# A sandwich layer's causal attention: diagonal key tiles first, and the epilogue pieces at other positions

## What was changed

Two things are changed in phase b. The key tiles of a strip are taken in another order: the two diagonal (masked) tiles first, then tiles 0 to 2s - 1. And the epilogue pieces get other fractions and another order; layer norms a and b of the second half move from the spill list, in the strip after next, to the main list of the next strip. `emit_S` and `emit_PV` now take a position and a tile; slots, banks and semaphores go by the position, the mask and V go by the tile. The diff, cut where only j was renamed:

```diff
-                main.append((0.40, outproj_h(0, 0)))
-                main.append((0.44, outproj_h(0, 1)))
-                main.append((0.48, outproj_h(1, 0)))
-                main.append((0.52, outproj_h(1, 1)))
-                main.append((0.54, lnattn_a(0)))
-                main.append((0.58, lnattn_b(0)))
-                main.append((0.78, ln2t_pe(0)))
-                main.append((0.84, xa_stage(0)))
-                main.append((0.87, ffn_h(0, 0)))
-                main.append((0.90, ffn_h(0, 1)))
-                main.append((0.93, lnffn_chain(0)))
-                spill.append((0.02, lnattn_a(1)))
-                spill.append((0.06, lnattn_b(1)))
+                main.append((0.20, outproj_h(0, 0)))
+                main.append((0.24, outproj_h(0, 1)))
+                main.append((0.36, lnattn_a(0)))
+                main.append((0.44, lnattn_b(0)))
+                main.append((0.50, outproj_h(1, 0)))
+                main.append((0.54, outproj_h(1, 1)))
+                main.append((0.62, lnattn_a(1)))
+                main.append((0.68, ln2t_pe(0)))
+                main.append((0.72, xa_stage(0)))
+                main.append((0.75, ffn_h(0, 0)))
+                main.append((0.79, ffn_h(0, 1)))
+                main.append((0.80, lnattn_b(1)))
+                main.append((0.84, lnffn_chain(0)))
+                spill.append((0.04, ln2t_pe(1)))
+                spill.append((0.07, xa_stage(1)))
                 if st.get("store1_thunk") is not None:
-                    spill.append((0.10, st["store1_thunk"]))
-                spill.append((0.30, ln2t_pe(1)))
-                spill.append((0.34, xa_stage(1)))
-                spill.append((0.34, store_stage(0)))
-                spill.append((0.38, ffn_h(1, 0)))
-                spill.append((0.42, ffn_h(1, 1)))
-                spill.append((0.46, lnffn_chain(1)))
+                    spill.append((0.07, st["store1_thunk"]))
+                spill.append((0.10, ffn_h(1, 0)))
+                spill.append((0.14, ffn_h(1, 1)))
+                spill.append((0.18, lnffn_chain(1)))
+                spill.append((0.28, store_stage(0)))
                 st["store1_thunk"] = store_stage(1)
                 return pre, main, spill
 
...
-                def emit_S(j):
-                    sp = j % 2
+                def emit_S(pos, tile):
+                    sp = pos % 2
...
-                    if j >= 2 * s:
-                        r = E("vector", lambda e, sp=sp, ms=(j - 2 * s): e.tensor_tensor(
+                    if tile >= 2 * s:
+                        r = E("vector", lambda e, sp=sp, ms=(tile - 2 * s): e.tensor_tensor(
...
-                            lhsT=V_buf[:, j * 1024 + vc * 128:j * 1024 + (vc + 1) * 128],
+                            lhsT=V_buf[:, tile * 1024 + vc * 128:tile * 1024 + (vc + 1) * 128],
...
-                for j in range(nt):
-                    st["ks"][j] = dma("gpsimd", KS[j % 4], lambda e, seq=seq, j=j: e.dma_start(
-                        out=Ktr[:, (j % 4) * 1024:(j % 4 + 1) * 1024], in_=k_scr[seq, j]),
-                        waits=[(PE, st["pe_slot"][j % 4])])
-                    emit_S(j)
-                    if j > 0:
-                        emit_PV(j - 1)
-                    while popped < n_pend and int(pend[popped][0] * nt) <= j:
+                order = [2 * s, 2 * s + 1] + list(range(0, 2 * s))
+                for pos in range(nt):
+                    tile = order[pos]
+                    st["ks"][pos] = dma("gpsimd", KS[pos % 4], lambda e, seq=seq, pos=pos, tile=tile: e.dma_start(
+                        out=Ktr[:, (pos % 4) * 1024:(pos % 4 + 1) * 1024], in_=k_scr[seq, tile]),
+                        waits=[(PE, st["pe_slot"][pos % 4])])
+                    emit_S(pos, tile)
+                    if pos > 0:
+                        emit_PV(pos - 1, order[pos - 1])
+                    while popped < n_pend and int(pend[popped][0] * nt) <= pos:
                         pend[popped][1]()
                         popped += 1
-                emit_PV(nt - 1)
+                emit_PV(nt - 1, order[nt - 1])
```

More of the change, by code:

```diff
@@ L859, in phase_b @@
                 popped = 0
-                def emit_S(j):
-                    sp = j % 2
-                    w = [(KS[j % 4], st["ks"][j]),
-                         (AC, ac_abs.get(j - 2, st["ac_abs_bank"][sp]))]
-                    if j == 0:
+                def emit_S(pos, tile):
+                    sp = pos % 2
+                    w = [(KS[pos % 4], st["ks"][pos]),
+                         (AC, ac_abs.get(pos - 2, st["ac_abs_bank"][sp]))]
+                    if pos == 0:
                         w += [(QS[s % 2], st["qs"][s % 2])]
-                    if j < 2:
+                    if pos < 2:
                         w.append((DV, st["dv_lread"]))
                     for dc in range(8):
-                        E("tensor", lambda e, j=j, dc=dc, sp=sp, qof=qof: e.matmul(
+                        E("tensor", lambda e, pos=pos, dc=dc, sp=sp, qof=qof: e.matmul(
                             out=SBp[:, sp * 512:sp * 512 + 256],
-                            lhsT=Ktr[:, (j % 4) * 1024 + dc * 128:(j % 4) * 1024 + (dc + 1) * 128],
+                            lhsT=Ktr[:, (pos % 4) * 1024 + dc * 128:(pos % 4) * 1024 + (dc + 1) * 128],
                             rhs=Qs[:, qof + dc * 256:qof + (dc + 1) * 256],
@@ L875, in emit_S @@
                             waits=w if dc == 0 else (), incs=[(PE, 1)] if dc == 7 else ())
-                    st["pe_slot"][j % 4] = PE.n
+                    st["pe_slot"][pos % 4] = PE.n
                     pe_sT = PE.n
@@ L880, in emit_S @@
                         func=AF.Abs, scale=1.0), waits=[(PE, pe_sT)], incs=[(AC, 1)])
-                    ac_abs[j] = r[AC]
+                    ac_abs[pos] = r[AC]
                     st["ac_abs_bank"][sp] = r[AC]
-                    wexp = [(AC, ac_abs[j])]
-                    if j >= 2 * s:
-                        r = E("vector", lambda e, sp=sp, ms=(j - 2 * s): e.tensor_tensor(
+                    wexp = [(AC, ac_abs[pos])]
+                    if tile >= 2 * s:
+                        r = E("vector", lambda e, sp=sp, ms=(tile - 2 * s): e.tensor_tensor(
                             out=Sa[:, sp * 256:(sp + 1) * 256], in0=Sa[:, sp * 256:(sp + 1) * 256],
                             in1=masks[:, ms * 256:(ms + 1) * 256], op=ALU.add),
-                            waits=[(AC, ac_abs[j]), (CONST, ld_consts)], incs=[(DV, 1)])
+                            waits=[(AC, ac_abs[pos]), (CONST, ld_consts)], incs=[(DV, 1)])
                         wexp.append((DV, r[DV]))
-                    wexp.append((PE, pe_pv.get(j - 2, st["pe_pv_slot"][sp])))
+                    wexp.append((PE, pe_pv.get(pos - 2, st["pe_pv_slot"][sp])))
                     r = E("scalar", lambda e, sp=sp: e.activation(
@@ L894, in emit_S, with emit_PV @@
                         waits=wexp, incs=[(AC, 1)])
[L895 to L901, removed]
+                    ac_exp[pos] = r[AC]
+                def emit_PV(pos, tile):
+                    sp = pos % 2
+                    last = (pos == nt - 1)
+                    frst = (pos == 0)
+                    w = [(AC, ac_exp[pos])]
                     first = True
@@ L908, in emit_PV @@
                             wv.append((AC, st["ac_otevac_b"][b_]))
-                        E("tensor", lambda e, j=j, sp=sp, vc=vc, b_=b_, col=col,
+                        E("tensor", lambda e, tile=tile, sp=sp, vc=vc, b_=b_, col=col,
                           stt=(frst and vc % 2 == 0),
@@ L918, in emit_PV @@
                     for qc in range(2):
-                        col = sp * 512 + 256 + qc * 16 + j // 2
+                        col = sp * 512 + 256 + qc * 16 + pos // 2
                         wl_ = [(DV, st["dv_lread"])] if (frst and qc == 0) else []
-                        E("tensor", lambda e, j=j, sp=sp, qc=qc, col=col: e.matmul(
+                        E("tensor", lambda e, sp=sp, qc=qc, col=col: e.matmul(
                             out=SBp[:, col:col + 1],
@@ L925, in emit_PV @@
                             waits=wl_, incs=[(PE, 1)] if qc == 1 else ())
-                    pe_pv[j] = PE.n
+                    pe_pv[pos] = PE.n
                     st["pe_pv_slot"][sp] = PE.n
-                for j in range(nt):
-                    st["ks"][j] = dma("gpsimd", KS[j % 4], lambda e, seq=seq, j=j: e.dma_start(
-                        out=Ktr[:, (j % 4) * 1024:(j % 4 + 1) * 1024], in_=k_scr[seq, j]),
-                        waits=[(PE, st["pe_slot"][j % 4])])
-                    emit_S(j)
-                    if j > 0:
-                        emit_PV(j - 1)
-                    while popped < n_pend and int(pend[popped][0] * nt) <= j:
+                order = [2 * s, 2 * s + 1] + list(range(0, 2 * s))
[8 more added lines that the diff above has]
+                    while popped < n_pend and int(pend[popped][0] * nt) <= pos:
                         pend[popped][1]()
```

(2 more changed lines are left out.)

## The program it belongs to

```python
def layer(x):
    x = x + layernorm(attn(layernorm(x)))
    x = x + layernorm(ffn(layernorm(x)))

def attn(x):            # x: (16, 4096, 1024) f32; all weights 1024 x 1024
    q = einsum('bsd,kd->bsk', x, Wq) + bq      # k, v likewise
    scores = einsum('bqk,bsk->bqs', q, k) / sqrt(1024)
    sign_mask = sign(scores) + (sign(scores) == 0)
    masked = where(causal, scores * sign_mask, -inf)     # = |scores|
    weights = softmax(masked)
    return einsum('bqv,dv->bqd', weights @ v, Wo) + bo

def ffn(x):             # w: int4-rounded kernel; a: 1024x16, b: 16x1024
    return x @ w + bias + (x @ a) @ b
```

## Where the time went without the edit

| | value |
|---|---|
| time, median of 3 runs | 3970.73 us (3903.82 to 4140.0) |
| time of the profiled execution | 3896.58 us |
| its span, slowest core (core 7) | 3893.5 us |
| spans of the 8 cores | 3864.4 to 3893.5 us |
| granted TensorE clock by core | 0.857 to 0.861 |
| PE busy | 2733.5 us (70%) |
| DVE busy | 1365.4 us (35%) |
| ACT busy | 1410.3 us (36%) |
| DMA, mean over the span | 89 GB/s |

### One profiled run, no edit

The page is one execution under the profiler, slowest core; times in us unless marked ns, Lnnn a source line. Parts: engine busy times, 40 slices in busy tenths (PEclk is TensorE's granted clock), DMA queues, the critical chain, the costliest instruction groups (busy, mean ns, idle before and its releaser), DMA issues.

```text
span 3893.5 us, 57317 instructions; the slowest of 8 cores (3864.4 to 3893.5 us)
## 1 busy us (share of the span) xinstructions
PE 2733.5 (70%) x17129; PEld 1663.4 (43%) x17129; DVE 1365.4 (35%) x2102; ACT 1410.3 (36%) x3137; POOL 408.2 (10%) x728
## 2 busy tenths in 40 slices
PE   2398896556666777778627899755667667787773
PEld 1233343334444555556413343333444445555551
DVE  3435454343334333332332211044343333333333
ACT  0145542233333333334315554323333333333331
POOL 0000001000111111111000000000011111111110
PEclk9999998778888889888758999877888888888986
DMA  4522223122233333333113222312122233333320
GB/s 156 195 89 79 99 75 133 44 76 63 71 93 103 91 97 96 101 106 101 58 60 121 84 76 65 125 46 76 63 71 93 80 96 92 107 105 98 101 75 16
DMA packets 96559, 348.16 MB, mean 89 GB/s; under 512 B 16245, under 2 KB 16373, under 8 KB 94858
## 3 DMA queue, kind: packets, MB, share of 16 engines
q0 software_dynamic: 64112, 226.54, 18.6%
q1 hardware_dynamic: 32154, 117.97, 8.9%
HBM read 266.85 MB, written 77.59 MB: 88 GB/s over the span
## 4 chain that ended last, share of the span: by engine, by line
PE 53%; DVE 23%; ACT 12%; issue 7%; DMA 4%; DVEq 1%; ACTq 1%; POOLq 0%; SPq 0%; POOL 0%
PE SBp L491 11%; PE OTp L911 11%; PE SBp L870 8%; DVE sqb L195 6%; DVE stats L192 6%; PE OTp L532 6%; PE LBp L751 3%; PE EB L751 3%; DVE sqb L216 2%; ACT stats L201 2%; ACT stats L203 2%; DVE t L661 2%; PE EB L639 1%; DVE xb L786 1%; ACT stats L199 1%
## 5 line engine op out<-in xcount | busy, mean ns | idle before, releaser
L911 PE MATMUL OTp<-PT,V_buf 128*128 128x256 bf16 x4352 | 660.1, 303 | 478.2 <-ACT PT L891 478.2
L870 PE MATMUL SBp<-Qs,Ktr 128*128 128x256 bf16 x4352 | 650.5, 302 | 150.4 <-DVE rl L609 106.8
L911 PEld LDWEIGHTS OTp<-PT,V_buf 128*128 128x128 bf16 x4352 | 458.5, 108 | 601.9 <-issue 511.4
L870 PEld LDWEIGHTS SBp<-Qs,Ktr 128*128 128x128 bf16 x4352 | 435.3, 107 | 287.1 <-issue 190.9
L491 PE MATMUL SBp<-lnT,wsl 128*128 128x512 bf16 x2048 | 488.0, 403 | 82.2 <-ACT Qs L498 49.6
L930 POOL DMA_DIRECT2D Ktr<-k_scr x544 | 300.2, 552 | 2090.6 <-PE SBp L870 1992.2
L491 PEld LDWEIGHTS SBp<-lnT,wsl 128*128 128x128 bf16 x2048 | 208.2, 103 | 356.6 <-issue 145.6
L878 ACT ACTIVATE Sa<-SBp 128x256 f32<-128x256 f32 x544 | 209.5, 385 | 404.9 <-PE SBp L870 379.7
L192 DVE TENSOR_REDUCE stats<-t 128x1 f32<-128x1024 f32 x160 | 195.2, 1220 | 404.9 <-ACT t L766 386.5
L208 DVE TENSOR_TENSOR stats<-stats 128x1 f32<-128x1 f32 x256 | 40.9, 160 | 839.9 <-ACT stats L206 833.8
L891 ACT ACTIVATE PT<-Sa 128x256 bf16<-128x256 f32 x544 | 227.3, 418 | 195.7 <-ACT Sa L878 95.2
(11 more groups left out here) (110 smaller groups left out, 2783.7 us busy)
## 6 DMA issues: line engine op xcount, KB each, us to landing
Ktr<-k_scr POOLq DMA_DIRECT2D x544, 256.0 KB, 3.0
xb<-x SPq DMA_DIRECT2D x128, 512.0 KB, 3.6
y<-xb POOLq DMA_DIRECT2D x64, 512.0 KB, 3.8
q_scr<-Qs POOLq DMA_DIRECT2D x32, 512.0 KB, 5.0
k_scr<-Ktr POOLq DMA_DIRECT2D x64, 256.0 KB, 2.9
Qs<-q_scr SPq DMA_DIRECT2D x32, 512.0 KB, 5.8
xb<-fk SPq DMA_DIRECT2D x8, 512.0 KB, 5.9
xb<-wo SPq DMA_DIRECT2D x8, 512.0 KB, 6.1
```

The source lines that it names most:

```text
L870: E("tensor", lambda e, j=j, dc=dc, sp=sp, qof=qof: e.matmul(out=SBp[:, sp * 512:sp * 512 + 256], lhsT=Ktr[:, (j % 4) * 1024 + dc * 128:(j ...
L911: lst=(last and vc % 2 == 1): e.matmul(out=OTp[b_][:, col:col + 256], lhsT=V_buf[:, j * 1024 + vc * 128:j * 1024 + (vc + 1) * 128], rhs=PT ...
```

## A guess before measuring

TensorE paces the strips but runs dry waiting for exponentials and reciprocals. 16 late strips x 14 us plus 16 short x 5 gave about 300 us, discounted to 230: 3670 us from 3896, range 3540 to 3820.

## Timing with the edit

Run time went down by 5.4%.

The changed kernel takes 3689.88 us (median of 10 runs, lowest 3682.16). Against the kernel before (lowest of 10 runs 3896.41 us) the ratio is 0.9459, 95% interval 0.9444 to 0.9475: 5.4% faster. Executions in which one half of the chip ran disturbed are left out of every ratio here, so medians alone can mislead.

A forecast was written before the change was run, and what follows sets the result against it.

The forecast's parts named there:

- Spacing the norms lets VectorE run ahead: In late strips, ScalarE finds norm sums ready; empties the strip-start hole (5 to 6 us) and a like one in mid-strip.
- Masking first takes about 3 us off each strip's end: At a strip's end the mask queues behind a norm on VectorE; masking first saves about 3 of TensorE's 6.39 us.
- The 2.91 us that the masked exponential waited: At a strip's end, the masked exponential's own wait, given as support for saving about 3 of 6.39 us.
- Some 14 us in a long strip: Gain per late strip: 3 + 5.5 + 5.5 - 3 = 11 us, and some 3 us by the clock; 16 such strips.
- 5.5 for each of two holes: In a late strip, 5.5 us gained at the strip's start and 5.5 us at a like hole in mid-strip.
- 5 in a short one: Short strips, whose pieces still fall together, gain perhaps a third: 5 us in each of 16.
- The discount from 300 to 230 us: Total gain over 32 strips cut from about 300 to 230 us, for stalls that move instead of going.
- The second half's feed-forward norm loses its cover: In a late strip, this norm loses the projections behind it that covered it and gives back about 3 us.
- Moving the second half's norms a and b empties the hole at the strip's start: At a late strip's start, the hole of 5 to 6 us should empty, counted as 5.5 us gained.
- The reciprocal may come 3 us later at each strip's start: Opposing case: norms near 0.80 to 0.84 delay it some 3 us; with ScalarE still blocked, near 3950 us; slower 0.03.
- Some 3 us a strip by the clock: In a late strip, some 3 us more gained because TensorE's holes halve the clock behind them.

## Afterwards

### Why the prediction was right in its total, and where its sum was wrong

The time measured, 3689.88 us, lies 20 us from the 3670 predicted and in the range of 3540 to 3820. **The main cause is the distance between norms a and b of a half in ScalarE's program order.** When b's first small ScalarE instruction comes one key tile behind a's, ScalarE stands there for 4.76 us until VectorE has finished a, added the residual and summed; exponentials queue behind it, and TensorE has a hole of 5.18 us, twice in the first sequence's last strip (32 key tiles). There b's first small instruction can start 7.1 us after a's (at 1873.15 us after 1866.02), for so long VectorE works in between, and what ScalarE can't fill of that with key tiles is its wait: 5.85 us with no tile between the norms, 4.76 with one, 2.32 with two, 1.50 with three, none with five. Changing only that distance in the old kernel (norm b from 0.58 to 0.70 of a strip and from 0.06 to 0.20) gave 3653.7 us, a ratio of 0.9356; putting norm b directly behind norm a in the changed kernel gave 3951.65 us, slower than before any change. The other two parts run alone gave little: the tile order made the old kernel 0.9% slower, and moving the second half's norms a and b into the next strip, two tiles apart, made it 0.6% faster, with nothing gained in the strips.

- Spacing the norms lets VectorE run ahead, so ScalarE finds the sums ready: right. ScalarE's waits at norm b in the last strip of the first sequence fell from 4.76 and 4.76 us to 1.50 and 0, and over the 16 strips of 18 to 32 tiles from 154.1 to 56.3 us.
- Masking first takes about 3 us off each strip's end: this step failed. The tile order alone made the kernel 0.9% slower (1.0091, interval 1.0045 to 1.0138), and without it the new pieces gave nearly the same as with it (0.9482, interval 0.9427 to 0.9537, against 0.9459). With the old places the hole only moved: in the last strip 2.7 us less at its end, 2.3 us more at its start. There norm a of the second half now stands behind the first mask on VectorE, so ScalarE waits 4.20 us for it in place of 1.30, and the second mask stands behind norm a. With the new places the feed-forward norm is some four tiles ahead of the mask in a long strip, and the tile order gives nothing there; it gives some 2 us in a short strip. The 2.91 us that the masked exponential waited were a real wait, but not a gain: I priced where the mask left and not where it arrived.
- Some 14 us in a long strip (3 for the mask, 5.5 for each of two holes, 3 back for the feed-forward norm, 3 by the clock), 5 in a short one: twice too much for the long ones. They gained 6.8 us each (109.1 us over 16), 4.8 of idle time and 2.1 of matmul time, and the short ones 4.0 (56.4 over 14). The discount from 300 to 230 us covered this by luck more than by reading. The two holes measured 5.18 us each (for the first, the rows that the prediction names show 4 us without TensorE work, and its 5 to 6 are an estimate). They shrank to 1.58 and 0.64, but the norms moved elsewhere made others. With norms a and b set apart and all else old, the long strips gained 13.6 us each; so the other moves gave back half of it. In the last strip of the first sequence the holes of 0.7 us and more sum to 17.0 us before, 11.1 in the changed kernel, and 7.1 with the norms set apart alone.
- The second half's feed-forward norm loses its cover and gives back 3 us: right in kind, a hole of 1.89 us in that strip, where before none followed it. The first half's feed-forward norm was overlooked: it now stands one tile behind the second half's norm b, ScalarE waits 3.23 us for it, and the hole is 3.65 us (before, with the mask behind it, 4.59).
- Moving the second half's norms a and b empties the hole at the strip's start: it does, but the move alone gained 23.4 us in the long strips and lost 28.6 in the short ones. The gain comes where there is distance.
- Not in the sum at all: the drains after each sequence's last strip, where there are no key tiles to hide behind. They shrank from 248.7 to 202.0 us. This is a fifth of the gain, and it comes from the place of the second half's norms a and b in the piece order (moved alone, they gave 43.7 us there): every kernel with the second half's norms a and b in the next strip's list had drains of 202 to 205 us, every one with it in the later list 242 to 249. In the first drain TensorE's wait for the last norm fell from 22.71 to 3.79 us.
- The reciprocal may come 3 us later at each strip's start: only at one strip of each sequence, that of 6 tiles (6.97 us to 10.72 in the first). Elsewhere it came earlier or at the same time: the wait fell from 106.8 to 64.1 us over the kernel, and at the start of the first sequence's strip of 12 tiles it was 7.82 us and is 1.10. In the short strips this is the wait that fell most, from 88.6 to 46.0 us. Against it the rank-16 product waits 85.9 us there for the transposed norm, in place of 13.1; the sum had no term for either.
- Some 3 us a strip by the clock: about right. The granted clock of the last strip rose from 0.88 to 0.96, and its matmuls' busy time fell by 3.8 us; over all long strips it fell by 2.1 us each. Behind the hole of 5.18 us at 1819 to 1824 us of the old kernel, TensorE ran the next four microseconds at a granted clock of 0.50, that is 1.2 GHz. The Trainium skill ("TensorE: Matmul & The Clock Gate", section "HAM oscillation — how this bites in real kernels") says that pauses of TensorE bring its clock down in mid-kernel; the trace agrees. Over the whole span this was 26.1 of 214.5 us.

What stays open: what each of the other moved pieces costs the long strips of the 6.8 us each that the full change lacks against the two norms set apart. The rows say where they are, over 16 strips: ScalarE stands 46.9 us longer at norm b (three tiles still leave 1.50 us in the first half of the last strip), 32.3 us longer at norm a and 11.3 us longer at the feed-forward norm; TensorE waits 80.7 us more for exponentials, and its matmuls take 27.7 us more. None of these was tried alone.

### What to carry to other kernels

When two engines hand a chain back and forth in program order, don't ask only how much work each has: read how long the first small instruction of each link waits. Put the second link far enough behind the first that its operand is ready when the in-order engine reaches it; here 4.76 us of waiting behind 0.20 us of work cost 5.18 us of TensorE, and moving two pieces by 0.12 and 0.14 of a strip gave 6.4%. Count the distance in work units and not in fractions: where a strip is short, or where another list is taken first, two different fractions are the same position. Price an instruction that moves at its new place in the queue as well as its old one, and look at the drain on its own.

### What the runs showed that I had not expected

- Part of the change beats the whole: 3653.7 us with two positions changed, 3689.88 with all of it.
- More holes can be faster: the waits for exponentials rose from 57 to 80 in number (1100 us of the old kernel, 1020 of the new) while their sum fell from 224.3 to 173.9 us, and short holes cost less behind them too: in the rows shown here, holes of 1.58 and 1.76 us are followed by matmuls at full clock (1.03 us for eight), and those of 5.18 us by matmuls at half of it (1.86 us for eight).
- Schedules don't mix: with the new lists in the last two strips only, the strip where both meet took 114.1 us; all old it takes 103.3 and all new 94.0. The two lists together put norms a and b at one position, and the hole there was 13.98 us.
